# Own values and the turn back in other places of a double attention stage, in a decoder of twelve sublayers on one core

## The edit

The product of a causal unit's own values (`own_v_tensor`, four matmuls of 128x256 in f32, eight instructions) leaves the step before the unit's and goes into the unit's own step, between its third scores round and its turned scores; its eviction (`own_v_vector`) follows the split of the maxima on VectorE. Unit 1 keeps its values in step 0, and unit 0 its own in the stage before. The turn back of the last unit's outputs goes, in causal steps, from behind the third scores round to behind the first. Where the next unit is causal, the turn of the mean (into bank 2) goes ahead of the second turned scores round. Scores of a causal unit now wait for its keys alone, and its outputs wait for the values.

```diff
--- before.py
+++ after.py
@@ -520,7 +520,7 @@
     qT, kT = s.qT[u.at], s.kT[u.at] if u.a.wide else keys_of(s, u)
     if r == 0:
         after(pe, s, u, "q")
-        after(pe, s, u, "kv")
+        after(pe, s, u, "k" if u.a.causal and before is not None else "kv")
         if before is not None:
             after(pe, s, before, "prob", before.a.rounds)
     else:
@@ -678,6 +678,8 @@
 
     v, nk = s.v[u.at], u.a.nk
     after(pe, s, u, "prob", u.a.rounds - 1 + c)
+    if u.a.causal:
+        after(pe, s, u, "kv")
     after(pe, s, before, "o")
     for j in (2 * c, 2 * c + 1):
         at = j % 2 * SEQ
@@ -1152,6 +1154,8 @@
             fp8_turn_tensor(k, pe, s, quant[p])
         if soon and soon.a.causal:
             turned_z_tensor(k, pe, s, soon, 3)
+        if last and now and now.a.causal:
+            pair_back_tensor(k, pe, s, last)
         if now:
             pair_scores_tensor(k, pe, s, now, last, 1)
         if older and older.a.causal:
@@ -1168,8 +1172,11 @@
             context_kv_tensor(k, pe, s, soon, 2)
         if now and now.a.causal:
             pair_scores_tensor(k, pe, s, now, last, 2)
-        if last:
+        if last and not (now and now.a.causal):
             pair_back_tensor(k, pe, s, last)
+        if now and now.a.causal and p >= 2:
+            after(pe, s, soon, "kv")
+            own_v_tensor(k, pe, s, now, 2)
         if now:
             if soon and soon.a.causal:
                 after(pe, s, soon, "zT")
@@ -1179,12 +1186,17 @@
         if p == ends:
             step_z_tensor(k, pe, one, 1, 3)
         if soon and soon.a.causal:
-            own_v_tensor(k, pe, s, soon, 2)
+            if p == 0:
+                own_v_tensor(k, pe, s, soon, 2)
             query_tensor(k, s, soon, s.zT, 3)
+            if last:
+                after(pe, s, last, "o")
+                after(pe, s, soon, "k")
+                turn_tensor(k, s.o, k.ps[:, 2, :]).then_inc(*s.sig.up(last.a.p + "oT_ps"))
         elif soon:
             if last:
                 after(pe, s, last, "o")
-                after(pe, s, soon, "kv")
+                after(pe, s, now if now.a.causal else soon, "kv")
                 turn_tensor(k, s.o, k.ps[:, 2, :]).then_inc(*s.sig.up(last.a.p + "oT_ps"))
             pe.wait_ge(*s.sig.at("hT", 0, soon.n, 1))
             query_tensor(k, s, soon, s.hT[soon.n % 2], 3)
@@ -1192,9 +1204,8 @@
             turned_scores_tensor(k, pe, s, now, 1)
         if p == ends:
             step_qk_tensor(k, pe, one, 1, 3)
-        if last and (soon is None or soon.a.causal):
+        if last and soon is None:
             after(pe, s, last, "o")
-            after(pe, s, soon, "kv")
             turn_tensor(k, s.o, k.ps[:, 2, :]).then_inc(*s.sig.up(last.a.p + "oT_ps"))
         if now and not now.a.causal:
             pair_outputs_tensor(k, pe, s, now, last, 0)
@@ -1304,9 +1315,11 @@
         if soon and soon.a.causal:
             if not now.a.causal:
                 own_k_vector(k, dve, s, soon, 2)
+        if now and now.a.causal and p >= 2:
+            own_v_vector(k, dve, s, now, 2)
         if last:
             mean_vector(k, dve, s, last)
-        if soon and soon.a.causal:
+        if p == 0:
             own_v_vector(k, dve, s, soon, 2)
         if later and later.a.causal:
             turned_z_vector(k, dve, s, later, own[later.n - 1])
```

## The computation

```python
def _mha(xq, xk, xv, Wq, bq, Wk, bk, Wv, bv, Wo, bo, causal):
    q = jnp.einsum('bsd,hde->bhse', xq, Wq) + bq[None, :, None, :]
    k = jnp.einsum('bsd,hde->bhse', xk, Wk) + bk[None, :, None, :]
    v = jnp.einsum('bsd,hde->bhse', xv, Wv) + bv[None, :, None, :]
    scale = 1.0 / jnp.sqrt(jnp.asarray(HD, q.dtype))
    scores = jnp.einsum('bhqe,bhke->bhqk', q, k) * scale
    if causal:
        mask = jnp.tril(jnp.ones((q.shape[2], k.shape[2]), bool))
        scores = jnp.where(mask, scores, jnp.finfo(scores.dtype).min)
    w = jax.nn.softmax(scores, axis=-1)
    out = jnp.einsum('bhqk,bhke->bhqe', w, v)
    out = out.transpose(0, 2, 1, 3).reshape(out.shape[0], out.shape[2], D)
    return out @ Wo + bo
...
x = x + _L1_xattn_ref(_layernorm(x, axis=-1), ctx_1024, ctx_1024, ...)
```

## Baseline

| | |
|---|---|
| time before, median of 3 (lowest, highest) | 3246.01 us (3242.64, 3250.09) |
| the profiled execution's own time | 3240.94 us |
| its span in the profile | 3239.2 us |
| TensorE busy | 2979.7 us (92%) |
| VectorE busy | 1885.2 us (58%) |
| ScalarE busy | 1236.1 us (38%) |
| granted TensorE clock, 1500 to 1650 us | 1.00 |
| one causal and one cross step together, about 1590 to 1650 us | 41.6 us |

### Its profile

How to read it: one execution, slowest core, us unless ns; L and a number is a source line. 1 busy time by engine, 2 the same in 40 slices (tenths; PEclk the granted TensorE clock), 3 DMA queues, 4 the chain that set the end, 5 groups by cost and what they waited for, 6 DMA issues and landing times.

```text
span 3239.2 us, 52265 instructions
## 1 busy us (share of the span) xinstructions
PE 2979.7 (92%) x20671; PEld 1975.9 (61%) x20671; DVE 1885.2 (58%) x6444; ACT 1236.1 (38%) x1935; POOL 453.1 (14%) x470
## 2 busy tenths in 40 slices
PE   7999999989898989888988899997999999998998
PEld 4766667855555546555655556565676667766653
DVE  5434343799999346675778867674234444334455
ACT  2222222336564423223333457653233333323533
POOL 0010101124443300000010346410000000000000
PEclk9999999999998899999999779899999999998999
DMA  3000000010000100000000110100000000000000
GB/s 126 1 1 1 1 1 1 1 51 1 2 1 2 33 32 1 1 4 3 2 1 1 26 31 24 49 2 27 1 1 1 1 1 1 1 1 1 9 1 26
DMA packets 22029, 37.76 MB, mean 12 GB/s; under 512 B 2132, under 2 KB 19733, under 8 KB 20760
## 3 DMA queue, kind: packets, MB, share of 16 engines
q1 hardware_dynamic: 20968, 34.02, 3.1%
q10 hardware_dynamic: 816, 0.39, 0.1%
HBM read 26.81 MB, written 2.10 MB: 9 GB/s over the span
## 4 chain that ended last, share of the span: by engine, by line
PE 75%; DVE 18%; ACT 4%; issue 2%; DMA 0%; DVEq 0%; SPq 0%; POOL 0%; ACTq 0%; POOLq 0%
PE ps L414 43%; DVE arena L567 3%; PE ps L619 2%; ACT arena L673 2%; PE ps L3018 2%; PE ps L2326 2%; PE ps L3037 2%; PE ps L2280 2%; PE ps L1557 2%; PE ps L515 2%; PE ps L726 2%; PE ps L685 2%; DVE arena L1895 1%; PE ps L552 1%; PE ps L2891 1%
## 5 line engine op out<-in xcount | busy, mean ns | idle before, releaser
L414 PE MATMUL ps<-weights,arena 128*128 128x256 f32 (+4 forms) x2480 | 703.7, 433 | 25.0 <-ACT arena L1704 5.6
L414 PEld LDWEIGHTS ps<-weights,arena 128*128 128x128 f32 (+1 forms) x2480 | 467.4, 199 | 192.0 <-issue 92.5
L414 PE MATMUL ps<-arena,weights 128*128 128x256 f32 (+4 forms) x1726 | 565.5, 476 | 14.8 <-DMA weights<-in_w_L_attn 6.1
L414 PEld LDWEIGHTS ps<-arena,weights 128*128 128x128 f32 (+1 forms) x1726 | 320.3, 193 | 220.9 <-issue 156.3
L414 PE MATMUL ps<-arena 128*128 128x256 f32 (+4 forms) x1618 | 426.6, 417 | 6.0 <-ACT arena L4552 1.5
L414 PEld LDWEIGHTS ps<-arena 128*128 128x128 f32 (+2 forms) x1618 | 298.1, 188 | 115.6 <-issue 75.1
L567 DVE TENSOR_REDUCE arena<-ps 128x16 f32<-128x1232 f32 (+2 forms) x96 | 179.0, 1865 | 149.7 <-PE ps L552 52.3
L673 ACT ACTIVATE arena<-ps 77x2048 f32<-77x2048 f32 (+1 forms) x112 | 210.0, 1875 | 107.8 <-PE ps L619 64.2
L1895 DVE MATCH_REPLACE8 arena<-arena 128x77 f32<-128x77 f32 x1024 | 214.3, 224 | 0.0
L854 POOL TENSOR_TENSOR x<-x,weights 128x512 f32<-128x512 f32 x32 | 43.8, 1371 | 1214.1 <-DVE arena L820 1165.1
L2293 ACT ACTIVATE arena<-ps 128x1536 f32<-128x1536 f32 x128 | 185.7, 1452 | 72.1 <-PE ps L2282 65.6
(11 more groups left out here) (410 smaller groups left out, 4480.6 us busy)
## 6 DMA issues: line engine op xcount, KB each, us to landing
arena<-arena SPq DMA_DIRECT2D x156, 32.0 KB
weights<-in_w_L_ffn SPq DMA_DIRECT2D x1, 3848.0 KB, 11.5
weights<-in_w_L_attn SPq DMA_DIRECT2D x1, 3840.0 KB, 15.5
weights<-in_w_L_xattn SPq DMA_DIRECT2D x3, 1024.0 KB, 6.3
weights<-in_w_L_ffn SPq DMA_DIRECT2D x1, 3072.0 KB, 9.9
x<-in_x SPq DMA_DIRECT2D x2, 1024.0 KB
weights<-in_w_L_xattn SPq DMA_DIRECT2D x1, 2048.0 KB, 7.5
out<-x SPq DMA_DIRECT2D x8, 256.0 KB, 2.2
```

The costliest lines, as they stand in the source:

```text
L414: ins = k.nc.tensor.matmul(out, lhsT, rhs, start=start and i == 0, stop=i == n - 1)
```

## Measured

About level: a run takes 0.42% less time than it did.

| | before | after |
|---|---|---|
| time, median (lowest, highest) | 3246.03 us (3242.64, 3250.09) | 3231.01 us (3227.4, 3235.8) |
| ratio, 95% interval | | 0.9958 (0.9945 to 0.9972) |
| span of the profiled execution | 3239.2 us | 3229.8 us |
| TensorE busy | 2979.7 us | 2975.9 us |
| a causal and a cross step together, with fp8 work | 41.6 us | 40.3 us |

The change made the kernel faster by 0.42%, 15.0 us. No work has gone: the page of the kernel before and, behind it, that of the changed one have the same numbers of instructions on TensorE, VectorE and ScalarE.

A forecast was written before the change was run, and what follows sets the result against it. The stage was taken as bound alternately, by TensorE in cross steps and by the chain through VectorE's maxima in causal ones. 11.0 - 3.4 - 2.4 = 5.2 us gained of 3246.0 gave 3241 us, range 3235 to 3247 us.

The forecast's parts named there:

- everything outside the stage: The kernel before and behind this stage: the forecast's sum has no term for it, only terms inside the stage.
- both give-backs: Losses set against 11.0 us: 3.4 us for the later second scores round, 2.4 us for the later output projection.
- What a cross step gains: Own values leave TensorE's chain in five cross steps and one causal step, 1.83 us each, 11.0 us together.
- What the turn back gives back: Causal steps: waiting for the raw copy delays the second scores round, 0.35 us in five, 0.8 us in two; 3.4 us.
- The two first periods: The two steps that follow a causal one: second scores round later by an estimated 0.8 us each.
- What VectorE's eviction gives back: The values' eviction, 0.69 us on VectorE's full queue, makes the output projection about 0.6 us late in four steps: 2.4 us.
- The case to the other side: Turn back costs 1.09 us in seven steps, eviction 0.69 us in six; near 3249 us; slower by over 0.2%: chance 0.07.

## Afterwards

### Why the prediction was wrong

The prediction had 3241 us with 3235 to 3247 us, a gain of 5.2 us; 3231.0 us was measured beside 3246.0 us, ratio 0.9958 (0.9945 to 0.9972), and in a second measurement 3231.4 beside 3242.3 us, ratio 0.9969 (0.9956 to 0.9981).

**The main cause of the gain.** The own values' products left the cross steps (1.73 us in each of five), where the chain of waits never leaves TensorE, for the wait for the last maximum in the causal step, where TensorE stood idle. With that move, and the turn of the mean moved as the change has it, but the turn back in its old place, the kernel measured 0.9966 (0.9954 to 0.9979), as much as the whole change; with the turn back's move alone it was slower, 1.0013 (1.0004 to 1.0022). The prediction had this cause and this sign.

**Which steps failed.** It took everything outside the stage as fixed, a term at nothing without a reason; it sized both give-backs too high (3.4 us for the turn back and 2.4 us for the eviction on VectorE, where by an estimate from the distances in the traces, 5 x 0.25 and 2 x 0.6, and 3 x 0.38, they were about 2.5 and 1.1 us); and it did not see that GpSimd's fills would take 3.3 us. In their place two traces of each kernel show this: from the turn of the maxima in the stage's first step to the end, the kernel before takes 1788.6 us both times and the changed one 1781.8 us both times. That is 6.8 us, 4.6 inside the stage and 2.2 behind it. Taken from 3246.0 us they give 3239 us, which lies in the range. What put the measured time below the range is a further part of the gain that no trace shows; see what stays open.

**What a cross step gains: right, and in part by luck.** 1.83 us were predicted, the half of the sixteen products' 3.65 us; 1.92 us left the chain from the projections to the next causal step's first scores (10.34 to 8.42 us). The values themselves were 1.73 us of that; the turn of the mean, now right behind other matmuls, costs 0.44 us instead of 0.59 us, which the prediction did not have.

**What the turn back gives back: mis-sized.** Predicted were 0.35 us in five causal steps and 0.8 us in two. It did delay the second scores round, for the reason given, its wait for the raw copy; but the mask products behind it, which cost 0.61 us after an idle wait, cost 0.44 us right behind the turn back, so 0.25 us were lost. The two first periods together, predicted as a gain of 0.2 us (1.83 less twice 0.8), gained 0.64 us (26.50 and 27.67 us became 27.13 and 26.40 us). The 0.8 us had been an estimate without a row; the first of the two periods grew by 0.63 us.

**What VectorE's eviction gives back: mis-sized.** Predicted were 0.6 us in four steps. The wait of the output projection for VectorE's copy did appear, 0.55 us, but the distance between the turned scores of a causal step and the next cross step grew only by 0.38 us (18.44 to 18.82 us), since the later mask products again start without a wait (0.44 for 0.61 us). In the last of the four steps it did not grow at all (19.44 and 19.45 us): there no GpSimd instruction lies beside VectorE's fp8 rounding, which takes 0.43 us where it takes 1.38 us in the others, and VectorE's copy ends 1.0 us before the projection starts. That the shorter rounding is the reason is read from the trace.

Outside of the step with the fills, the sum is 8.3 us gained (the differences of the other fourteen distances between the second traces of the two kernels), where the same terms were predicted at 5.8 us, that is 5.2 us and the 0.6 us of that step.

**What was not seen: GpSimd's fills.** VectorE's fp8 rounding of step 10 stood still for 6.56 us beside three fills of GpSimd, and in the changed kernel for 10.02 us. The distance there grew by 3.64 us; if 0.38 us of them are the eviction's, as in the other steps, 3.3 us are the fills'. So the stage gained 4.6 us in the traces, and that this lies near the predicted 5.2 us is two errors that cancel. That the fills are the cause of the stand-still is shown: with them one step later, the rounding took 1.38 us in both kernels, and the kernel before was 0.21% faster; inside the stage the change was then worth 8.8 us in one pair of traces. Why it lasts longer in the changed kernel is not shown: the rounding starts 0.29 us behind GpSimd's product and 1.03 us ahead of the first fill in both. It goes with the move of the values (10.02 us with that move alone, 6.56 us with the turn back's alone). The Trainium skill, page "SBUF — State Buffer", section "Who interferes with whom", says that a tensor_scalar of VectorE in its two-port modes and GpSimd share a port pair that one holds for a whole instruction, and that tensor_reduce never contends. The traces agree for the tensor_scalar (0.43 us alone, 1.38 us beside one GpSimd product, 6.56 and 10.02 us beside the fills too), and for the reduction, which took 1.44 us right beside a fill, as without one.

**What lies behind the stage.** The traces have 1.9 us more between step 15 and the next stage's first steps, in both pairs. There the projection ran for 3.24 us in the kernel before and 2.16 us in the changed one; the lines of the chain, before and after:

```profile
1780.76 3.24 PE ps L414 x8
...
1776.22 2.16 PE ps L414 x8
```

The granted clock was 0.56 from 1780 to 1784 us in the one and 0.87 from 1776 to 1779 us in the other. And of a row of small VectorE instructions, 0.17 us each, three took 0.53 to 0.58 us in the kernel before and one, 0.49 us, in the changed one, each of them beside an instruction of GpSimd. Together these are the 1.9 us. Why the lower clock and GpSimd's work fall otherwise against these instructions was not tried. The prediction took everything outside the stage as fixed.

**The case to the other side.** The prediction's strongest way to a loss, near 3249 us, does not add up: 1.09 us in seven steps and 0.69 us in six are 11.8 us against a gain of 11.0 us, a loss of 0.8 us and not of 2; with half of the gain gone it would be 6.3 us, and a loss of 2 us would be 3248 us. None of it came: the turn back cost 0.25 us in five steps and some 0.6 us in two, and in the cross steps the chain stayed on TensorE.

**What stays open.** The traces explain 6.8 us from the stage's entry to the end; the second measurement's interval, 6 to 14 us, holds that, the first one's, 9 to 18 us, does not. All that two traces of one kernel differ in lies ahead of the stage's entry, where no instruction was changed (2.8 us between the two of the kernel before, whose entries are at 1450.64 and 1447.84 us). Single executions of the same kernel lie up to 10 us apart (3237.7 to 3247.3 us), and the time goes with the mean granted clock of the execution: five of 3237.7 to 3238.1 us had 0.957, three of 3246.2 to 3247.3 us 0.954 to 0.955. The second trace of the kernel before was one of its fastest executions, 3238.1 us, beside a median of 3241.2 us, and the changed kernel's was its median one, 3231.4 us. Why the measured gain is larger than that of the traces is not settled. The range of the prediction, 6 us to each side, had no room for this scatter, which alone is as wide, on top of two give-backs that were both sized too high.

### What to carry to other kernels

Work that moves from a stretch where the chain never leaves an engine into that engine's wait elsewhere was worth all that it took of the chain here (1.73 us in each cross step), and matmuls that follow others without a wait cost less than the same ones after it (0.44 for 0.61 us): price the give-backs along the chain and not by the delay of a start. Before summing, look in all periods of the loop for the one that differs, here a step of 26.1 us among steps of 18.5 us; its cause, a neighbour on another engine, can take back what the change gives. Look as well at an instruction that is equally long in most steps: the rounding's 1.38 us were 0.43 us of its own and a wait for GpSimd. A move that only lengthens one idle stretch of TensorE can cost more than its delay: with the wait before the turned scores at 2.5 us instead of 1.5 us, TensorE came back at the lower clock in four of seven steps, and with 1.5 us in none.

### What the runs showed of the hardware

VectorE's tensor_scalar took 0.43 us alone, 1.38 us beside a GpSimd product of 1.39 us that began 0.29 us earlier, and 10.02 us behind that product and three fills in a row: once blocked, it did not get in between them, though in the kernel before it got in after the second (6.56 us). A cast of 128x32 elements took 3.58 us for 0.20 us beside such a fill.

After 9.20 us of waiting in the changed kernel, TensorE's eight projection matmuls took 3.78 us for 1.99 us, and the same after 5.15 us in the kernel before; the stretch around them in the changed one:

```profile
1672.00:1682.00 10.00, 5.33 (x32) 3.75 (x36) 7.35 (x9) 0.00 (x0) 2.15 (x1) 0.54 0.00 1
```

Its granted clock is 0.54, so nearly all of it at the lower level, 1.2 GHz. With the turn back alone moved, a wait of 2.50 us before the turned scores of step 6 was followed by 0.72 in the six microseconds around it. The same wait came in seven steps, and the 32 products behind it took 1.90 to 2.09 us in four of them and 1.17 to 1.18 us in three: the wait alone does not decide.
